# Six segments of 4, 6, 6, 6, 6 and 4 groups in place of eight of four, with a new order of the work

**Profile.** How to read it: one execution, slowest core, us unless ns; L and a number is a source line. 1 busy time by engine, 2 the same in 40 slices (tenths; PEclk the granted TensorE clock), 3 DMA queues, 4 the chain that set the end, 5 groups by cost and what they waited for, 6 DMA issues and landing times.

```text
span 2684.1 us, 42289 instructions
## 1 busy us (share of the span) xinstructions
PE 2188.0 (82%) x12283; PEld 1611.6 (60%) x12283; DVE 1935.8 (72%) x5507; ACT 1954.5 (73%) x3553; POOL 1722.1 (64%) x1541
## 2 busy tenths in 40 slices
PE   4787779999999999999999999999898888887000
PEld 2454457676666676666666666667676777776000
DVE  4578885787789898888998988889876644445222
ACT  4767777898888889788998887888877776556000
POOL 0035543333777767774777776777767677667776
PEclk8888889999999999899999998999989998878555
DMA  7423333333444444443444433343334455544110
GB/s 160 199 105 124 123 119 98 98 104 100 116 133 116 116 121 125 120 129 104 112 121 118 114 106 92 109 120 110 103 95 125 137 164 154 143 136 141 38 33 25
DMA packets 441408, 309.09 MB, mean 115 GB/s; under 512 B 55519, under 2 KB 420811, under 8 KB 437477
## 3 DMA queue, kind: packets, MB, share of 16 engines
q1 hardware_dynamic: 361140, 208.39, 26.6%
q0 software_dynamic: 73728, 65.37, 9.7%
q10 hardware_dynamic: 6320, 32.63, 3.1%
HBM read 158.66 MB, written 181.40 MB: 127 GB/s over the span
## 4 chain that ended last, share of the span: by engine, by line
PE 40%; ACT 28%; DVE 14%; issue 10%; POOL 7%; DMA 0%; ACTq 0%; SPq 0%; POOLq 0%; DVEq 0%
PE PS L848 8%; PE PS L860 8%; POOL yg L1141 7%; PE PS L772 4%; PE PS L854 3%; ACT hT L1088 3%; ACT s_t L1081 2%; PE PS L645 2%; PE PS L833 2%; ACT xT L1073 2%; ACT ff L1002 2%; PE PS L734 2%; PE PS L638 2%; PE PS L641 1%; ACT yo L1094 1%
## 5 line engine op out<-in xcount | busy, mean ns | idle before, releaser
L1124 POOL DMA_INDIRECT xs<-xtok,rows x768 | 833.6, 1085 | 671.7 <-DVE rows L1437 346.0
L1141 POOL DMA_INDIRECT yg<-ys,rows x768 | 886.3, 1154 | 281.9 <-issue 244.9
L860 PE MATMUL PS<-wdn,hT 64*128 x2560 | 389.8, 296 | 84.3 <-ACT hT L1088 83.1
L860 PEld LDWEIGHTS PS<-wdn,hT 64*128 64x128 f32 x2560 | 330.3, 199 | 196.3 <-issue 193.1
L848 PE MATMUL PS<-wgu,xT 128*128 x2560 | 392.2, 300 | 17.1 <-ACT xT L1073 15.8
L848 PEld LDWEIGHTS PS<-wgu,xT 128*128 128x128 f32 x2560 | 341.2, 205 | 90.8 <-issue 74.5
L1094 ACT ACTIVATE yo<-PS 128x512 f32<-128x512 f32 x320 | 189.2, 591 | 92.0 <-PE PS L860 90.7
L854 PE MATMUL PS<-eye,p_t 128*64 128x128 f32 x1280 | 209.0, 289 | 51.0 <-DVE p_t L1494 50.2
L1487 DVE TENSOR_SCALAR s_t<-s_t 128x256 f32<-128x256 f32 x320 | 102.7, 323 | 198.9 <-ACT s_t L1078 197.0
L1503 DVE TENSOR_TENSOR yg<-yg,gates 126x768 f32<-126x768 f32 x128 | 121.9, 952 | 139.3 <-DMA yg<-ys,rows 139.3
L854 PEld LDWEIGHTS PS<-eye,p_t 128*64 128x64 f32 x1280 | 144.3, 118 | 125.9 <-DVE p_t L1494 68.7
(11 more groups left out here) (260 smaller groups left out, 4721.2 us busy)
## 6 DMA issues: line engine op xcount, KB each, us to landing
xa<-xs SPq DMA_DIRECT2D x320, 256.0 KB
ys<-yo SPq DMA_DIRECT2D x320, 256.0 KB, 2.6
xs<-yg ACTq DMA_DIRECT2D x24, 1152.0 KB, 4.4
xs<-xtok,rows POOLq DMA_INDIRECT x768
yg<-ys,rows POOLq DMA_INDIRECT x768
hs<-h SPq DMA_DIRECT2D x32, 252.0 KB
hr<-hs SPq DMA_DIRECT2D x32, 252.0 KB
out<-hr SPq DMA_DIRECT2D x32, 252.0 KB
```

Of the source, the lines that this page charges most:

```text
L860: last = mm(M[:, t], hT[:, t], wdn[:, bass.ds(e, 128)], start=True, stop=True)
L1124: pool.indirect_dma_start(xs[s % COPIES][0:ROWS[s], :], bass.IndirectOffsetOnAxis(ap=rows[:, b % HELD, i:i + 1].bitcast(u32), axis=0), xto ...
L1141: pool.indirect_dma_start(yg[0:T, n % YB, j * D:(j + 1) * D], None, ys[s % COPIES][0:ROWS[s], :], bass.IndirectOffsetOnAxis(ap=rows[:, b % ...
```

**Starting point.**

| | before |
|---|---|
| time, median of 3 | 2677.54 us (2673.23 to 2685.19) |
| the profiled execution | 2685.91 us, span 2684.1 us |
| TensorE busy | 2188.0 us, 82% |
| VectorE busy | 1935.8 us, 72% |
| ScalarE busy | 1954.5 us, 73% |
| GpSimd busy | 1722.1 us, 64% |
| HBM read, written | 158.66 MB, 181.40 MB |

**Reference program.**

```python
h = _L0_tok_ref(x, ...)                          # log-space GRU scan over the frames
h = h + _L0_attn_ref(_layernorm(h), ...)         # 8 heads, decay matrix, gated, then a 4x FFN
h = h + _L0_ffn_ref(_layernorm(h), ...)          # routed experts
...
# _L0_ffn_ref: E = 64 experts, TOP_K = 6, F = 64
router_probs = softmax(x @ router_w.T + bias)
topk_p, topk_i = top_k(router_probs, 6)
expert_in = expert_in.at[se, safe_slot].set(x_flat[st])      # sort tokens by expert
hg, hu = expert_in @ w_gate, expert_in @ w_up
expert_out = (silu(hg) * hu) @ w_down
sparse = segment_sum(fg[:, None] * expert_out, dst)          # weigh, add back per token
return shared_out + sparse
```

**Change tried.**

`SEGS` goes from eight segments of four groups to 4, 6, 6, 6, 6 and 4. Everything worked out from it follows: tiles, units, the size of the buffers (`MAXROWS`), the zero fills. All leads are new, the units of the first two segments have tables of their own, and the patience (how much later a step may start and still be taken for its smaller `due`) moves from VectorE to ScalarE. The durations in `WORK` are the same in both kernels.

```diff
-SEGS = (4, 4, 4, 4, 4, 4, 4, 4)
+SEGS = (4, 6, 6, 6, 6, 4)
...
 LEAD = {
...
-    "unit": {"load": 2684, "T": 3047, "xT": 2676, "G": 2648, "ge": 10650, "gm": 2207, "L": 2190, "h": 2959, "H": 12179, "hT": 2413,
-          "Y": 1661, "yo": 3673, "put": 19539},
-    "comb": {"gather": 22793, "weigh": 14804, "turn": -3467, "loadh": 14790, "out": 18799, "put": 11734},
+    "unit0": {"load": -2357, "T": 10671, "xT": -1079, "G": 887, "ge": -2660, "gm": -878, "L": -3506, "h": -6415, "H": 316, "hT": -2433,
+          "Y": -2147, "yo": -3764, "put": 7943},
+    "unit1": {"load": 29502, "T": -2160, "xT": -851, "G": -995, "ge": -1479, "gm": -1428, "L": -506, "h": -3515, "H": -290, "hT": -1375,
+          "Y": -2153, "yo": -3174, "put": -7522},
+    "unit": {"load": -1308, "T": 790, "xT": -249, "G": 793, "ge": 139, "gm": -361, "L": 1129, "h": 4214, "H": 1098, "hT": 711, "Y": 383,
+          "yo": 712, "put": -169},
+    "comb": {"gather": 8794, "weigh": -1514, "turn": -3372, "loadh": 785, "out": 71, "put": -1167},
 }
-PATIENCE = {"DVE": 0.38}
+PATIENCE = {"ACT": 0.01}
...
         line, name, i = key
-        turn, kind = float(i), name
+        turn, kind, lead = float(i), name, line
         if line == "unit":
             s = UNIT_SEG[i]
             turn = FIRST[s] + SEGS[s] * (i - UNIT0[s]) / UNITS[s]
+            lead = f"unit{s}" if s < 2 else "unit"
...
-        return PERIOD * turn + LEAD[line][kind]
+        return PERIOD * turn + LEAD[lead][kind]
```

More of the change, by code:

```diff
@@ L159 @@
 LEAD = {
[12 rows of a table removed]
[L172 to L176, removed]
-    "unit": {"load": 2684, "T": 3047, "xT": 2676, "G": 2648, "ge": 10650, "gm": 2207, "L": 2190, "h": 2959, "H": 12179, "hT": 2413,
-          "Y": 1661, "yo": 3673, "put": 19539},
-    "comb": {"gather": 22793, "weigh": 14804, "turn": -3467, "loadh": 14790, "out": 18799, "put": 11734},
[12 rows of a table added]
+    "rt": {"router": 21867, "top": 22679, "match": 31024, "mask": 28237, "rank": 1441, "exp": 6280, "pos": 4880, "gates": 29527,
+          "pages": 16704, "keys": 33894, "rows": 7104, "pick": 10994},
+    "sh": {"sh_g": 5464, "she": 3805, "shm": 5032, "shs": 1612, "shg": 4049, "sh_u": 8797, "sh_h": 2922, "sh_d": 7324, "h1s": 382,
+          "store": -1156},
+    "seg": {"table": -56, "tabm": -56, "row": -56, "scatter": 716, "landed": -56},
+    "unit0": {"load": -2357, "T": 10671, "xT": -1079, "G": 887, "ge": -2660, "gm": -878, "L": -3506, "h": -6415, "H": 316, "hT": -2433,
[5 more added lines that the diff above has]
+    "comb": {"gather": 8794, "weigh": -1514, "turn": -3372, "loadh": 785, "out": 71, "put": -1167},
 }
-PATIENCE = {"DVE": 0.38}
+PATIENCE = {"ACT": 0.01}
 class Schedule:
```

**Outcome.** New time over old: 1.0099, so slower.

The changed kernel takes 2701.92 us (median of 3 runs, 2695.74 to 2713.61) against 2677.54 us: a ratio of 1.0099, 95% interval 1.0068 to 1.0129. It is 24 us slower. The profiled execution has a span of 2693.9 us, 9.8 us more than the profiled one of before.

A forecast was written before the change was run, and what follows sets the result against it. GpSimd's indirect DMAs were taken to set the end, with TensorE close behind. Idle time cut by 80 to 100 us, less 30 to 50 us coming back, gave net about 50 us and 2625 us, range 2550 to 2695 us.

The forecast's parts named there:

- GpSimd sets the end: GpSimd from 800 us to the end at 2684 us: 1,236 of its 1,536 indirect DMAs, one every 1.52 us, TensorE close behind.
- A unit costs TensorE 3.75 us and 32 of them 120 us: TensorE's units, 320 becoming 288: 120 us less work, giving about 2555 us only if GpSimd could follow.
- The first segment's smaller leads start its gathers earlier: GpSimd's early idle time: earlier first-segment gathers and sooner scatters from fewer units take away 80 to 100 us.
- The second segment's gathers come later: GpSimd's second-segment gathers wait for six groups and 52 units, not four and 40: 30 to 50 us come back.
- GpSimd's part after 800 us can't be shortened: GpSimd's DMAs from 800 us to the end: this part can only be filled earlier; its largest named wait is 35.7 us.
- The strongest way to the other side: Second segment starves GpSimd of 48 DMAs, 73 us, while the first gains under 40 us: about 2710 us; slower given 0.18.
- The tail stays as it was: Tail of gathers at the end: expected as before, since first and last segment keep their size.

**Why the prediction was wrong.**

The main cause: GpSimd's 1,536 indirect DMAs set the end, so what the change saves on TensorE only makes the tail longer, and the changed kernel issues fewer of them early on. From 600 to 1200 us it issued 348 in place of 380, 32 DMAs or 46 us of work. Of these, 13 were lost before 800 us, where the first segment's gathers began 51 us later, and 19 behind it, where the second segment, now of six groups, left GpSimd without a gather from 1005 to 1113 us. With the 5 it was ahead at 600 us and 20 made up behind 1200 us, 7 were still owed at 2480 us. That is 10 us, as much as the spans of the two profiled executions differ; for the other 14 us of the medians' 24 us there is no trace.

The prediction said 2625 us (2550 to 2695) with 0.68 for faster; the time is 2701.92 us, and slower.

**GpSimd sets the end: right.** The changed kernel has 32 units fewer and 75 us less of TensorE's work, and its last unit is done 63 us sooner; all of it went into a longer tail of gathers, with 188 in place of 138 left, from 207 us (2477 to 2684) to 281 us (2413 to 2694). With a third of the gathers left out of both kernels and the order played for that, the same change made the kernel 51 us faster (2584.65 to 2533.98 us) instead of 24 us slower. The Trainium skill, "DMA: Bandwidth & Descriptors", section "SWDGE vs HWDGE vs iDMA", says that DMAs issued from GpSimd have their descriptors computed by its own processors; the trace agrees in so far as each indirect DMA holds GpSimd about 1.0 us (scatter) or 1.07 us (gather) in the median with 0.30 us between them, also in the tail where the DMA engines are 0.14 busy. The Trainium skill, "Perfetto Trace Analysis", section "Identifying the Most-Contended Engine", takes the engine with the highest occupancy, and judges TensorE by other measures; among the rest, ScalarE (73%) or VectorE (72%) would come ahead of GpSimd (64%) in the kernel before. Here the measurement decides for GpSimd: its share leaves out the gaps ahead of its DMAs ("issue", 526 us in all), and is an average over a start in which it has little to do.

**A unit costs TensorE 3.75 us and 32 of them 120 us, which can reach the end only as far as GpSimd can follow: the condition was right, the term too large.** The units' four groups of matmuls fell by 151 us, from 1201 us to 1050 us (340 + 342 + 187 + 181), but TensorE's whole busy time only by 75 us, from 2188.0 to 2113.2 us, so the matmuls of the other stages, the same in number, take 76 us more; those of the FFN's second product, 129.8 us before, take 137.9 us. With the segments changed alone the whole fell by 65 us, so this doesn't hang on the new order. With long segments only as the fifth and sixth of seven, 16 units fewer, it fell by as much as 70 us, so TensorE's busy time does not follow the number of units. Why the other stages' matmuls take longer was not looked into. The last unit came 63 us sooner.

**The first segment's smaller leads start its gathers earlier and save 80 to 100 us of GpSimd's idle time: this is the step that failed.** The number of a lead says nothing by itself; all leads were new, and only the played order tells which step comes first. The first gather started at 725.2 us instead of 674.6 us, and the first unit was copied out at 390.2 us instead of 377.9 us. The kernel with the new order and segments of four has the same late first units (391.6 us), and with the segments changed alone the first unit (377.4 us) and the first gather (669.1 us) came as before; so this comes from the order and not from the segments. GpSimd was only 5 DMAs, 7 us, ahead at 600 us, and at 800 us it was 8 behind, 11 us. So the term that was put at 80 to 100 us gained was a loss of about 11 us; with 27 us lost from 800 to 1200 us and 29 us won behind 1200 us, the sum is 10 us lost where the prediction had 50 us won.

**The second segment's gathers come later and cost 30 to 50 us: right in kind, and near in size.** From 600 to 1200 us GpSimd issued 348 DMAs instead of 380, 46 us of its work, of which the 19 behind 800 us, 27 us, are the second segment's. It did 126 gathers in place of 182 there, and its waits for rows were 74.3 us in place of 4.7 us. With the segments changed alone it was 336, 63 us of work, all of it behind 800 us, and the kernel took 2737.31 us, 64 us more than before. The new order makes the gap without gathers shorter (108 instead of 217 us) and pays for it with the late first segment. With longer segments only as the fifth and sixth of seven, where the second and third segment's gathers came as early as before, it was 383, and the kernel took 2658.15 us, 21 us less than before. So longer segments are not bad as such; it is the second one that did harm, because until its units are written GpSimd has only scatters to do, and these wait for the stages that make their rows.

**GpSimd's part after 800 us can't be shortened: wrong.** With long segments only as the fifth and sixth of seven, GpSimd had done 307 instructions by 800 us, the kernel before 306, and the profiled span was 28 us shorter all the same. The kernel before issued one DMA every 1.52 us in that part and every 1.43 us in the tail, about 110 us of slack over 1,236 of them. The prediction took the rest of the idle time there for gaps between DMAs, but beside the 35.7 us of waits for rows there was nearly as much for buffers that VectorE frees:

```profile
POOL yg L1141 <- DVE ysum L1512: 34.9, 15, 7.4
```

In the changed kernel's whole run this wait was 11.6 us.

**The strongest way to the other side, 2710 us, by the second segment starving GpSimd while the first gains little: this is what came,** with 46 us lost instead of 73 us, and about 36 us won back elsewhere, most of it behind 1200 us, where the changed kernel issued 20 DMAs more. That 2710 us lies so close to 2701.92 us is in part luck, as neither size was right. The gain behind 1200 us stands from 2000 to 2480 us, with 338 DMAs in place of 309; there the waits for freed buffers fell from 33.7 to 1.8 us and those for rows from 14.8 us to under 2 us. In the kernel with late long segments, 17 more were issued behind 1200 us. What makes that possible was not isolated; with the segments or the order changed alone, the waits for freed buffers from 2000 to 2480 us stayed (33.8 and 44.2 us).

**The tail stays as it was: wrong.** The last segment kept its size, but the tail is what GpSimd still owes when the last unit is done, and that grew by 74 us: the 63 us by which the last unit came sooner and the 10 us that were lost.

**What to carry to other kernels.**

Count how many instructions the limiting queue issues in each stretch, in both kernels: if its pace hardly changes and its backlog lasts to the end, its lost issues times its pace are the loss, and engines that finish sooner only make the tail longer. When work is batched so that one queue's second kind of work becomes ready only at the end of a batch, keep the early batches small until that queue has a backlog, and make the later ones large; here that gave 2658.15 us against 2679.35 us. The counts bear this out for three pairs of traces: 7 DMAs owed and 10 us of span, 35 and 52 us with the segments changed alone, 20 more issued and 28 us less with longer segments only as the fifth and sixth. With the order changed alone 7 were owed too, but the span was 22 us longer, since units were still being worked on after 2480 us. To test for a bottleneck by taking load off it in a kernel whose order is laid down beforehand, play the order anew with the lighter load, or the other engines' old order hides what was freed.

**What the runs showed of the hardware.**

GpSimd's pace of indirect DMAs hardly changed with what else ran: in the kernel before it issued 70 in the 100 us from 2500 us, where TensorE and ScalarE are almost idle and the DMA engines 0.14 busy, and 33 to 36 in the first 50 us of each 100 us from 1300 to 2100 us, where the DMA engines were 0.35 to 0.51 busy. Each gather took 1.07 us in the median and some up to 2.48 us, with 0.30 us ahead of the next.

A sixth fewer gathers gave only 22 us in the kernel before, although they are 128 x 1.43 = 183 us of GpSimd's time. Much of the rest went into waits for buffers, whose release was tied to VectorE's fixed order: from 2150 to 2450 us they were 78.6 us instead of 33.7 us, and 121.1 us instead of 34.9 us in the whole run.
